# A graph attention kernel: bases and step positions kept in PSUM, a chained selection, and accumulator additions placed among the marks

**Profiler page.** How to read it: one execution, slowest core, us unless ns; L and a number is a source line. 1 busy time by engine, 2 the same in 40 slices (tenths; PEclk the granted TensorE clock), 3 DMA queues, 4 the chain that set the end, 5 groups by cost and what they waited for, 6 DMA issues and landing times.

```text
span 1249.6 us, 22903 instructions
## 1 busy us (share of the span) xinstructions
PE 968.9 (78%) x6512; PEld 880.5 (70%) x6513; DVE 1028.5 (82%) x3139; ACT 615.4 (49%) x1328; POOL 883.9 (71%) x887
## 2 busy tenths in 40 slices
PE   8876787688886888768988867889777787888870
PEld 6765676578775887657888756788667677777760
DVE  7999898899989999888999887999766765555557
ACT  7852584248732598222887322788433332222225
POOL 1317777777777777777777777777777777777752
PEclk9996699659975699775899665899867866555555
DMA  6202222222222222222222222222522222222222
GB/s 174 89 9 71 77 80 74 66 74 80 78 77 70 77 78 77 73 77 70 77 78 79 71 76 73 78 77 80 152 76 80 77 76 78 77 79 76 79 61 77
DMA packets 67240, 98.33 MB, mean 79 GB/s; under 512 B 33127, under 2 KB 53204, under 8 KB 67134
## 3 DMA queue, kind: packets, MB, share of 16 engines
q0 software_dynamic: 41040, 84.10, 24.6%
q1 hardware_dynamic: 26094, 12.94, 3.7%
HBM read 89.77 MB, written 7.22 MB: 78 GB/s over the span
## 4 chain that ended last, share of the span: by engine, by line
DVE 43%; issue 18%; POOL 16%; PE 13%; DVEq 7%; ACT 2%; DMA 1%; SPq 0%; POOLq 0%; ACTq 0%
POOL kv L510 16%; DVE acc L1191 10%; DVEq L425 6%; DVE prod L1210 5%; DVE place_m L1125 4%; PE ps_r L666 4%; DVE wv L1220 4%; DVE score L1230 2%; PE ps_q L652 2%; DVE steps_m L871 2%; DVE place_m L1132 2%; PE ps_a L635 2%; DVE place_m L1129 1%; DVE ohb L1199 1%; DVE clipped L1238 1%
## 5 line engine op out<-in xcount | busy, mean ns | idle before, releaser
L510 POOL DMA_INDIRECT kv<-kv_table,dst_s x855 | 858.5, 1004 | 303.6 <-issue 299.1
L666 PE MATMUL ps_r<-wv,oneh 128*128 128x100 f32 x1752 | 328.3, 354 | 104.1 <-DVE wv L1220 103.1
L652 PE MATMUL ps_q<-qt,onehT 128*128 x1760 | 316.9, 344 | 100.5 <-ACT onehT L775 93.9
L666 PEld LDWEIGHTS ps_r<-wv,oneh 128*128 128x128 f32 x1752 | 298.0, 260 | 127.9 <-DVE wv L1220 125.7
L652 PEld LDWEIGHTS ps_q<-qt,onehT 128*128 128x128 f32 x1760 | 289.1, 252 | 124.1 <-issue 124.0
L727 ACT ACTIVATE steps_m<-iota_f,pos_t 125x254 f16<-125x254 f32 (+4 forms) x652 | 255.9, 482 | 12.1 <-PE ps_b L635 8.6
L1191 DVE TENSOR_TENSOR acc<-acc,ps_r 128x100 f32 x876 | 220.1, 251 | 29.4 <-PE ps_r L666 3.6
L1210 DVE TENSOR_TENSOR prod<-ps_q,kv 128x480 f32<-128x480 f32 x176 | 115.0, 653 | 153.8 <-DMA kv<-kv_table,dst_s 91.2
L775 ACT ACTIVATE onehT<-ps_t 128x640 f32<-128x640 bf16 x176 | 124.0, 705 | 217.9 <-PE ps_t L678 211.4
L768 ACT ACTIVATE wv<-clipped 128x20 f32<-128x20 f32 x176 | 38.5, 219 | 351.1 <-DVE clipped L1238 350.7
L781 ACT ACTIVATE oneh<-ohb 128x640 f32<-128x640 bf16 x176 | 164.5, 935 | 0.9 <-PE ps_r L666 0.9
(11 more groups left out here) (212 smaller groups left out, 692.9 us busy)
## 6 DMA issues: line engine op xcount, KB each, us to landing
kv<-kv_table,dst_s POOLq DMA_INDIRECT x855
kv_table<-kv SPq DMA_DIRECT2D x7, 672.0 KB, 3.4
acc<-in_x_dram SPq DMA_DIRECT2D x6, 336.0 KB, 8.4
steps_m<-in_x_dram SPq DMA_DIRECT2D x6, 336.0 KB, 5.2
out_dram<-kv SPq DMA_DIRECT2D x6, 336.0 KB
dst_i<-in_dst_dram SPq DMA_DIRECT2D x1, 415.0 KB
src_i<-in_src_dram SPq DMA_DIRECT2D x1, 346.7 KB
acc<-in_x_dram SPq DMA_DIRECT2D x1, 288.0 KB, 4.4
```

Source lines behind the costliest of these rows:

```text
L510: nc.gpsimd.indirect_dma_start(kv[:, nm, u, :], None, kv_dram, bass.IndirectOffsetOnAxis(ap=dst_s[:, n * U + u:n * U + u + 1], axis=0)).th ...
L652: last = nc.tensor.matmul(ps_q[nm % 2][:, u * D:(u + 1) * D], onehT[:, nm % 2, u * P:(u + 1) * P], qt[:, bass.ds(blks[u], 1), :].rearrange ...
L666: last = nc.tensor.matmul(to, oneh[:, nm % 2, u, :], wv[:, nm % 2, u, :], start=True, stop=True)
```

**Starting point.**

| what | value |
|---|---|
| measured time, median of 3 runs (lowest to highest) | 1250.57 us (1249.82 to 1255.41) |
| time of the profiled execution; its span | 1251.4 us; 1249.6 us |
| VectorE (DVE) busy | 1028.5 us, 82% |
| TensorE (PE) matmuls busy | 968.9 us, 78% |
| GpSimd (POOL) busy | 883.9 us, 71% |
| of it the gathers, L510 | 855 of mean 1004 ns, 858.5 us; 303.6 us of idle before them, 299.1 us of it "issue" |
| VectorE idle before L1210 (`multiply`) | 153.8 us: 91.2 us until the gather's DMA, 46.5 us "issue", 14.2 us until ps_q |
| chain that ended last | DVE 43%, issue 18%, POOL 16%, PE 13%, DVE's sequencer 7% |

**Reference program.**

```python
def _layernorm(x, axis=-1, eps=1e-05):
    m = jnp.mean(x, axis=axis, keepdims=True)
    v = jnp.var(x, axis=axis, keepdims=True)
    return (x - m) / jnp.sqrt(v + eps)
...
        q = (embeds[rows] @ qW).reshape(e, HEADS, dh)
        k = (embeds[cols] @ kW).reshape(e, HEADS, dh)
        v = (embeds[cols] @ vW).reshape(e, HEADS, dh)
        scores = jnp.clip(jnp.einsum('ehd,ehd->eh', q, k), -10.0, 10.0)
        exp_s = jnp.exp(scores)
        norms = jax.ops.segment_sum(exp_s, rows, num_segments=nvar)[rows]
        w = exp_s / (norms + 1e-08)
        res = jax.ops.segment_sum(w[:, :, None] * v, rows, num_segments=nvar).reshape(nvar, d)
        return embeds + res
    x = _layernorm(x + _L0_gnn_ref(x, L0_gnn_qW, L0_gnn_kW, L0_gnn_vW, src, dst), axis=-1)
    return x
```

**Patch.**

- The bases are copied, after the scan, from `kb_m` in SBUF into PSUM bank `ps_b` (as 32-bit words), and `select` reads them there. GpSimd clears `kb_m` once at the start.
- The step positions `pos_h` become the fourth row of `held`; for the groups after the first they are copied with the other three to PSUM, and `theta_g` is made from that copy.
- `select` uses two areas in place of four: each product is chained with `link`, and so is each sum behind it; an `add_up` is placed behind either while any is left. `add_one` is called among the marks too, after every fifth.
- In `tiles`, `blocks_of` and the wait for `s_res` move from before `multiply` and behind `weigh` to behind `reduce`; in an iteration with a ranking piece they come behind `build` and `clip` as well. In the others one addition fewer stands ahead of `clip`, and the last two stand inside `unit`.

```diff
--- before.py
+++ after.py
@@ -161,7 +161,6 @@
         iota_i = sb("iota_i", [P, IW], i32)
         iota_f = sb("iota_f", [P, IW], f32)
         iota_s = sb("iota_s", [P, P, SU], f16)
-        pos_h = sb("pos_h", [EP, CMAX], f16)
         iota_g = sb("iota_g", [P, TMAX + 1, KG], f16)
         theta_g = sb("theta_g", [EP, 2, TMAX + 1, KG], f16)
         iota_u = sb("iota_u", [P, NB], u16)
@@ -188,15 +187,15 @@
         dst_i = sb("dst_i", [EP, EC], i32)
         tmp_i = sb("tmp_i", [EP, CMAX], i32)
         bin_u = sb("bin_u", [EP, CMAX], u16)
-        held = sb("held", [EP, 3, CMAX], f16)
+        held = sb("held", [EP, 4, CMAX], f16)
         pos_t = sb("pos_t", [EP, EC], f32)
 
         rank_u = sb("rank_u", [EP, CMAX], u16)
         same_u = sb("same_u", [EP, 3, CMAX], u16)
         steps_m = sb("steps_m", [P, max(NB * CMAX, 2 * NPC * PC * D)], f16)
-        place_m = sb("place_m", [EP, max(28 * CMAX, 6 * P * SU)], u16)
+        place_m = sb("place_m", [EP, max(14 * CMAX, 6 * P * SU)], u16)
         kst_m = sb("kst_m", [EP, NB * (KMAX + 2)], f16)
-        kb_m = sb("kb_m", [EP, NB * (KMAX + 2)], u16)
+        kb_m = sb("kb_m", [EP, (NB * (KMAX + 2) + 1) // 2 * 2], u16)
         cnt_f = sb("cnt_f", [EP, NB], f32)
         cnt = sb("cnt", [EP, NB], f16)
         step_i = sb("step_i", [EP, NB], i32)
@@ -231,11 +230,11 @@
 
         ps_b_m = pb("ps_b", [P, 512], f32)
         LW = P * SU
-        held_b = ps_b_m[0:EP, :].bitcast(f16)[:, 0:3 * CMAX].rearrange("p (i c) -> p i c", i=3)
+        held_b = ps_b_m[0:EP, :].bitcast(f16)[:, 0:4 * CMAX].rearrange("p (i c) -> p i c", i=4)
 
         def payload(g):
 
-            return [(held_b if g else held)[:, i, 0:GC[g]] for i in range(3)]
+            return [(held_b if g else held)[:, i, 0:GC[g]] for i in range(4)]
 
         lhs_m = place_m[:, 0:6 * LW].bitcast(f16)
         lhs_1 = lhs_m[:, 0:2 * LW].rearrange("p (i q c) -> p i q c", i=2, c=SU)
@@ -299,6 +298,7 @@
         ps_q = [pb(f"ps_q{i}", [P, 512], f32) for i in range(2)]
         ps_r = [pb(f"ps_r{i}", [P, 512], f32) for i in range(2)]
         ps_p = ps_r + ps_t
+        assert 2 * CMAX <= 512 and NB * (KMAX + 2) < 1024
         ps_last = [ps_r[(NBT - 1) % R % 2]] + ps_q + ps_t
 
         s_x = [sem(f"s_x{i}") for i in range(4)]
@@ -485,6 +485,7 @@
                 nc.gpsimd.memset(times_f[:, k:k + 1], float(a))
                 last = nc.gpsimd.memset(plus_f[:, k:k + 1], float(b))
             last.then_inc(s_times, 1)
+            nc.gpsimd.memset(kb_m[:, :], 0)
             nc.gpsimd.memset(dif[:, :, :], 0.0).then_inc(s_zero, 1)
             def copy_q(i):
                 pool.wait_ge(s_prjc, PC * (i + 1))
@@ -851,9 +852,9 @@
             def group_views(g):
                 C, K = GC[g], GK[g]
                 return (C, steps_m[0:EP, 0:NB * C].rearrange("p (b c) -> p b c", b=NB),
-                        place_m[:, 0:28 * C].rearrange("p (b c) -> p b c", c=C),
+                        place_m[:, 0:14 * C].rearrange("p (b c) -> p b c", c=C),
                         kst_m[:, 0:NB * (K + 2)].rearrange("p (b k) -> p b k", b=NB),
-                        kb_m[:, 0:NB * (K + 2)].rearrange("p (b k) -> p b k", b=NB))
+                        ps_b_m[0:EP, :].bitcast(u16)[:, 0:NB * (K + 2)].rearrange("p (b k) -> p b k", b=NB))
 
             def mark(g, i):
 
@@ -869,6 +870,8 @@
                     link(nc.vector.tensor_scalar(flip[:, 0:C], flip[:, 0:C], float(P - 1), None, ALU.mult))
                 for b in range(NB * i // 4, NB * (i + 1) // 4):
                     last = nc.vector.tensor_scalar(steps[:, b, :], bin_u[:, 0:C], float(b), None, ALU.is_equal)
+                    if b % 5 == 4 and b < NB - 1:
+                        add_one()
                 if i == 3:
                     last.then_inc(s_mark, 1)
 
@@ -1038,6 +1041,8 @@
             def base(g, i):
 
                 K = GK[g]
+                if g == 0 and i == 0:
+                    dve.wait_ge(s_zero, 1)
                 n = 4 if K > 20 else 2
                 for q in range(n * i // 2, n * (i + 1) // 2):
                     b0, b1 = NB * q // n, NB * (q + 1) // n
@@ -1046,35 +1051,23 @@
                                                         0.0 if b0 == 0 else endp[0:EP, b0 - 1:b0], ALU.add, ALU.max)
                 if i:
                     link(last)
+                    words = (NB * (K + 2) + 1) // 2
+                    link(nc.vector.tensor_scalar(ps_b_m[0:EP, 0:words].bitcast(i32), kb_m[:, 0:2 * words].bitcast(i32), 0,
+                                                 None, ALU.bitwise_or))
                 else:
                     add_one()
-
-            chosen = {}
 
             def select(g, i):
 
                 C, steps, pl, _, kb = group_views(g)
                 K, n = GK[g], NB // 7
                 bs = slice(n * i, n * (i + 1))
-
-                def rows(k):
-                    return pl[:, 0:n, :] if k == 0 else pl[:, n * (1 + k % 3):n * (2 + k % 3), :]
-
-                def add(k):
-                    dve.wait_ge(s_own, max(chosen[0], chosen[k]))
-                    chosen[0] = step(nc.vector.tensor_tensor(rows(0), rows(0), rows(k), ALU.add))
-                    add_one()
-
-                chosen[i] = step(nc.vector.tensor_tensor(rows(i).rearrange("p b (j k) -> p b j k", k=K),
-                                                         steps[:, bs, :].rearrange("p b (j k) -> p b j k", k=K),
-                                                         kb[:, bs, 1:K + 1].unsqueeze(2).to_broadcast([EP, n, H, K]),
-                                                         ALU.mult))
-                add_one()
-                if i > 1:
-                    add(i - 1)
-                if i == 6:
-                    add(i)
-                    dve.wait_ge(s_own, chosen[0])
+                to = (pl[:, n:2 * n, :] if i else pl[:, 0:n, :]).rearrange("p b (j k) -> p b j k", k=K)
+                marks = steps[:, bs, :].rearrange("p b (j k) -> p b j k", k=K)
+                bases = kb[:, bs, 1:K + 1].unsqueeze(2).to_broadcast([EP, n, H, K])
+                link(nc.vector.tensor_tensor(to, marks, bases, ALU.mult))
+                if i:
+                    link(nc.vector.tensor_tensor(pl[:, 0:n, :], pl[:, 0:n, :], pl[:, n:2 * n, :], ALU.add))
 
             def tree(g):
 
@@ -1090,13 +1083,13 @@
                 link(nc.vector.tensor_tensor(t, pl[:, 0, :], rank_u[:, 0:C], ALU.add))
                 link(nc.vector.scalar_tensor_tensor(s, t, P - 1, flip[:, 0:C], ALU.bitwise_and, ALU.bitwise_xor))
                 link(nc.vector.tensor_copy(held[:, 2, 0:C], s))
+                link(nc.vector.tensor_scalar(t, t, 7, None, ALU.logical_shift_right))
+                link(nc.vector.tensor_scalar(held[:, 3, 0:C], t, 0.5, None, ALU.add))
                 if g:
-                    words = [a.rearrange("p (i c) -> p i c", i=3)[:, :, 0:C // 2]
-                             for a in (ps_b_m[0:EP, 0:3 * CMAX // 2].bitcast(i32),
+                    words = [a.rearrange("p (i c) -> p i c", i=4)[:, :, 0:C // 2]
+                             for a in (ps_b_m[0:EP, 0:4 * CMAX // 2].bitcast(i32),
                                        held[:, :, :].rearrange("p i c -> p (i c)").bitcast(i32))]
                     nc.vector.tensor_scalar(words[0], words[1], 0, None, ALU.bitwise_or)
-                link(nc.vector.tensor_scalar(t, t, 7, None, ALU.logical_shift_right))
-                link(nc.vector.tensor_scalar(pos_h[:, 0:C], t, 0.5, None, ALU.add))
                 nc.vector.tensor_scalar(pos_t[:, c0:c1], t, 0.5, None, ALU.add).then_inc(s_pos, 1)
                 dve.wait_ge(s_pos, g + 1)
 
@@ -1107,7 +1100,7 @@
                 cols = bass.ds(v * SU, SU)
 
                 here = cols if g == 0 else slice(v * SU - C0[g], v * SU - C0[g] + SU)
-                upper, lower, place = payload(g)
+                upper, lower, place, pos_h = payload(g)
 
                 def spread(a):
                     return a[:, here].unsqueeze(1).to_broadcast([EP, P, SU])
@@ -1135,8 +1128,6 @@
             def differ(g):
 
                 T = TS[g]
-                if g == 0:
-                    dve.wait_ge(s_zero, 1)
                 for i, cum in enumerate((cum_a, cum_b)):
                     dve.wait_ge(s_cum, 2 * g + i + 1)
                     nc.vector.tensor_tensor(dif[:, i, 0:T], cum[:, 0:T], cum[:, 1:T + 1],
@@ -1255,16 +1246,16 @@
                     return
                 if isinstance(m, int) and m == NBT - 2:
                     coming[m - 1] = blocks_of(mybir.EngineType.DVE, m - 1)
+                multiply()
+                weigh()
+                reduce()
+                if mid:
+                    build()
+                    clip()
                 if there(m - 2):
                     blks = blocks_of(mybir.EngineType.DVE, m - 2)
-                multiply()
-                weigh()
-                if there(m - 2):
                     dve.wait_ge(s_res, m - 2 + 1)
                 if mid:
-                    reduce()
```

(11 more changed lines are left out.)

**Forecast.** GpSimd's gathers were taken to set the end: 855 at 0.947 + 0.30 us, a floor of about 1066 us. Some 16 us back from slow gathers, with VectorE's costs and gains, was taken as 13 us net: 1237 us, range 1227 to 1247.

**Effect.** Slower: a run takes 0.65% more time than it did.

The changed kernel took 1259.74 us (median of 6 runs, 1258.09 to 1261.11) where the kernel before took 1251.2 us beside it (1249.41 to 1255.41). The ratio is 1.0065 with a 95% interval of 1.0047 to 1.0083: slower by 0.65%, outside the predicted range and on its other side.

What follows compares the result with a forecast made beforehand.

Steps and rivals of the forecast that it cites:

- Gathers would lose less time to VectorE, by some 16 us: GpSimd gathers beside VectorE in five rankings: PSUM bases and divided marks bring back some 16 of 48 us lost.
- the whole loss of 48 us: 855 gathers, mean 1004 ns against median 947: 48 us lost to slow gathers, laid to the five rankings.
- its own share for the last ranking: Last group's ranking: 7.6 us lost, 3.0 under marks, 3.1 in selection; 2 and 1.3 expected back.
- GpSimd sets the end, so what the gathers save comes off the time, if VectorE keeps pace: Gathers from 88.9 to 1209.0 us set the end; VectorE must keep pace or GpSimd waits for a pick.
- The register load would show by 0.1 to 0.2 us in a sorting iteration: VectorE in the sorting stages: the moved register load may show by 0.1 to 0.2 us.
- Rankings would pay 1.9 us each for the copy and the chain, and win half of the bare load: Each ranking pays a 0.6 us copy and 13 links at 0.1; each ranking iteration regains half of 1.06 us.
- The strongest way to the other side, 1262 us: Load bare in all sorting iterations, VectorE behind, picks late: 100 at 0.25 us, less 13, 1262 us; slower given 0.07.

**Why the prediction was wrong.**

The prediction was 1237 us, range 1227 to 1247; the kernel took 1259.74 us, 0.65% more than before. Point by point:

**Gathers would lose less time to VectorE, by some 16 us: right in size, and in part by luck.** They took 843.7 us in place of 858.5, 14.8 us less. The reasons were only partly right. The prediction laid the whole loss of 48 us to the rankings; of what the gathers took above 0.947 us each, only 31 us lay there, 12 us in the sortings and 7 us behind the last pick. By its own share for the last ranking (3.3 of 7.6 us to come back) these 31 us would give 13. It put more on the marks than on the selection (2 and 1.3 us of the 3.3). Over the five rankings the gathers beside the selection lost 6.6 us in place of 19.2, those beside the marks 4.4 in place of 6.1. All eight kernels agree on the selection: beside it the gathers of the three with the old one lost 14.3 to 19.2 us, those of the four with the new one and its bases in PSUM 6.6 to 7.2, and those of the one with the new one and its bases in SBUF 9.7. So the place of the bases accounts for 2.5 us of it; whether the rest comes from the chain, the additions in between or the two areas was not separated. The sum of all gathers says less: the new order of the iterations by itself, with bases, selection and marks as before, already brought it from 858.5 to 842.1 us.

The Trainium skill, page SBUF — State Buffer, section "SBUF: two separate sides", says that VectorE and GpSimd share a pair of ports by an exclusive lock, and that GpSimd can't write its DMA descriptors while an instruction of VectorE in a two-port mode holds it. The slow gathers agree with it in part: 3.56 us under 25 one-source marks and 1.41 us beside a sum with two SBUF inputs, against 0.95 us beside an instruction with one input in PSUM. But another run of 25 such marks, of 3.14 us, held none of the gathers beside it (0.98 us at most).

**GpSimd sets the end, so what the gathers save comes off the time, if VectorE keeps pace: the condition failed, and this made the result.** GpSimd idled 22.0 us more between its gathers, against 14.8 us won. All of its long waits lay before 525 us. One was for a pick, that of the second group (7.7 us, before 1.5); most of the rest, some 17 us in 16 places, were waits for the results of the iteration six back, without which the next gathers may not start. Behind 525 us GpSimd never waited. There the picks were in time although late: the last came at 912.5 us in place of 900.6, still 12 us ahead of its first gather. In the kernel before, GpSimd had worked nearly without a pause while VectorE was busy 49.5 of 50 us in a sorting stage (600 to 650 us). When both are that full, neither engine's saving shows without the other's.

**The register load would show by 0.1 to 0.2 us in a sorting iteration: the term that was mis-sized.** This is the main cause. The load of the five block numbers, moved behind the reduction, left 0.33 us of VectorE bare, and three of four sorting iterations went from 5.76 to 6.18 us. The five sortings took 478.2 us in place of 460.9; the first three alone took 10.2 us more, and it is by those that GpSimd came to wait. The 17.3 us are 0.23 us an iteration over 76 of them. Even the 0.1 to 0.2 us of the prediction come to 8 to 15 us over these iterations, as much as the gain, and its sum did not draw this. Putting the load back ahead of the multiplication in the sorting iterations alone, with everything else as changed, took the sortings to 458.6 us and the kernel from a ratio of 1.0065 to 0.9943 (0.9918 to 0.9967), 1243.5 us. About half of that came as less waiting of GpSimd (10.0 us), the other half as faster gathers (8.3 us), which had been expected to stay; that half may be luck. In the old place the load, 1.34 us where it is bare, stood behind two queued one-hot instructions that start 0.73 us apart, 1.46 us of work, and was hidden. In the new place at most the weighing and the reduction are left, 1.13 us. The timeline of the kernel before has both numbers. The Trainium skill, page Perfetto Trace Analysis, section "Sequencer Loop", has engine instructions pushed into a queue while control instructions are worked off by the sequencer itself; by that rule a load costs only what the queue ahead of it doesn't cover. The trace agrees in the main: no gap behind 1.46 us of queued work, 0.33 us behind 1.13 in three iterations of four, 1.34 us behind nothing. The fourth iteration, with the same 1.13 us ahead and no gap, it leaves open.

**Rankings would pay 1.9 us each for the copy and the chain, and win half of the bare load: right in sign, the win was larger where it was measured alone.** With the new ranking parts and the old order of the iterations, the five rankings took 361.0 us in place of 352.0, so 1.8 us each. With the new order alone they took 344.0, so 1.6 us less each; with both, 346.1. What the prediction didn't see is that these two belong together: a chained selection leaves nothing queued, so a load behind it is bare by 1.34 us, where at the end of a selection it had been bare by 0.2 us. This makes 5.7 of the 9.0 us by which the rankings grew with the new parts and the old order. That is why undoing the whole order of the iterations didn't help (1258.5 us, 1.0061): it healed the sortings (458.7 us) and spoiled the rankings.

**The strongest way to the other side, 1262 us, was the one that came true** in its main steps: the bare load in the sorting iterations and VectorE falling back. It was given 7 in 100. Its numbers fit less well than its sum: the load was bare in 57 of 76 sorting iterations and not in 100, those were 0.42 us longer and not 0.25, and only one of the late picks held GpSimd up. The sorting iterations before, packed without a gap, were at hand to say that what is laid on one is paid up to 76 times.

What of the change is good: in the kernel before, the new order with the load left ahead of the multiplication in the sorting iterations gave 0.9968 (0.9950 to 0.9985). The ranking parts on top of it gave 0.9943, not told apart from it by the intervals. Open is why dividing the marks seems worth half a per cent, when it moved the sum of the gathers by 1.3 us.

**What to carry to other kernels.**

Before moving a register load (or any work of a sequencer), add up what is queued on the engine ahead of it in the old place and in the new: what is not covered is paid in every iteration. A chain of semaphore waits empties the queue, so a load belongs behind unchained work. Multiply a small cost by how often it is paid before calling it small. Where two engines are both full, measure the change in each and in the waits between them, and where in time the waits lie: here one was given 14.8 us and waited 22 us more for the other.

**What the runs showed of the hardware.**

- Like runs of VectorE instructions hit a gather quite differently. The kernels with undivided marks have eleven such runs of 24 or 25 marks over 160 elements. Five took 2.73 to 2.87 us, and each stretched one gather from 0.95 to between 2.57 and 3.56 us. Six took 3.02 to 3.27 us and stretched none. The marks are slower just where the gathers get through; what decides which it is was not found.
- In the fourth sorting of the changed kernel every fourth iteration escaped the bare load (5.76 us in place of 6.18), with the same instructions ahead of it. The runs don't show why.
